# Fourth sum of h ahead of the third's low part in unit 11; the first q as 128 and 384 columns; the last output tile in two pieces

### What does this kernel compute?

```python
# x: (4, 512, 512), ctx: (4, 512, 256), W_up and W_gate: (2048, 512), W_down: (512, 2048)
q = ctx @ Wq.T + bq
k = ctx @ Wk.T + bk
x = x + tanh(g_xattn[0]) * einsum('bln,bmn->blm', layernorm(x), softmax(q @ k.T))
wu, wg, wd = ternary_quant(W_up), ternary_quant(W_gate), ternary_quant(W_down)
z = layernorm(x)
out = x + tanh(g_ffn[0]) * ((silu(z @ wu.T) * (z @ wg.T)) @ wd.T)
```

### What was edited?

In the first attention step the four half projections become k in two pieces of 256 columns and q in pieces of 128 and 384; VectorE adds the bias of the first q piece, and ScalarE adds the others. In unit 11 GpSimd makes S4 before S3's low part, and ScalarE makes S4's high part before the high part of h21 and before unit 12's copy for product 7. In group 1 the products j = 2 are taken in one go at the very end, their last tile as two pieces of 128 columns; VectorE's evictions and SyncE's stores follow the new order.

```diff
--- before.py
+++ after.py
@@ -154,7 +154,7 @@
         HSLOT = {"11": 0, "12": 1, "21": 2, "22": 3}
         G0, G1 = NU, NU + 4
         PART = (1, 5, 6, 3, 7, 2, 4)
-        FIN = [(0, j, t) for t in range(NT) for j in PART] + [(1, j, t) for j in (1, 6, 5, 7, 2, 3, 4) for t in range(NT)]
+        FIN = [(0, j, t) for t in range(NT) for j in PART] + [(1, j, t) for j in (1, 6, 5, 7, 3, 4, 2) for t in range(NT + (j == 2))]
         PLACE = {(12, "11"): (2, 0), (12, "21"): (2, 2), (12, "22"): (2, 4), (12, "S1"): (2, 6),
                  (12, "S2"): (3, 0), (12, "S3"): (3, 2), (12, "S4"): (3, 4), (13, "S2"): (3, 6),
                  (13, "11"): (4, 0), (13, "22"): (4, 2), (13, "S1"): (4, 4), (13, "S3"): (4, 6),
@@ -301,11 +301,20 @@
                 return ps_c[(t + 1) % 2][:, o:o + 256]
             if j in (1, 6, 7, 4):
                 return bank[t][:, 0:256]
-            return bank[(4 if j in (5, 3) else 6) + t // 2][:, (t % 2) * 256:(t % 2 + 1) * 256]
-
-        def fin_rows(j, t):
+            if j == 2:
+                return bank[(6, 7, 4, 5, 6)[t]][:, 0:256 if t < NT - 1 else 128]
+            return bank[4 + t // 2][:, (t % 2) * 256:(t % 2 + 1) * 256]
+
+        def fin_cols(g, j, t):
+
+            if g == 0 or j != 2 or t < NT - 1:
+                return 0, 256
+            return (0, 128) if t == NT - 1 else (128, 256)
+
+        def fin_rows(g, j, t):
             b, c = TARGET[j]
-            return y_tile(b, t)[:, c * 256:(c + 1) * 256]
+            lo, hi = fin_cols(g, j, t)
+            return y_tile(b, min(t, NT - 1))[:, c * 256 + lo:c * 256 + hi]
 
         def cb(n, c):
             return cbuf[c][n % len(cbuf[c])]
@@ -446,12 +455,14 @@
                 sp.wait_ge(d_spill, 16 * 8)
                 sp.dma_start(x_sb[:, b * NT * DM:(b + 1) * NT * DM].rearrange("p (i n) -> p i n", i=NT),
                              x1_dram[b].rearrange("i p n -> p i n")).then_inc(d_re[b], 16)
-            for j in (7, 2, 3, 4):
+            for j in (7, 3, 4, 2):
                 b, c = TARGET[j]
-                for t in range(NT):
+                for t in range(NT + (j == 2)):
+                    lo, hi = fin_cols(1, j, t)
+                    row = min(t, NT - 1) * P
                     sp.wait_ge(s_ef, fin_done(1, j, t))
-                    sp.dma_start(out[2 + b, t * P:(t + 1) * P, c * 256:(c + 1) * 256], fin_rows(j, t)).then_inc(d_out, 16)
-            sp.wait_ge(d_out, 16 * 4 * NT)
+                    sp.dma_start(out[2 + b, row:row + P, c * 256 + lo:c * 256 + hi], fin_rows(1, j, t)).then_inc(d_out, 16)
+            sp.wait_ge(d_out, 16 * (4 * NT + 1))
 
 
         @block.gpsimd
@@ -579,12 +590,15 @@
                 if k > 0:
                     hold(pool, s_slo["S2"], k)
                 pool.tensor_tensor(sum_f32("S2"), h_of(n, "22"), sum_f32("S3"), ALU.subtract).then_inc(s_sh["S2"], 1)
-                low_s(n, "S3")
+                if n != G1 - 1:
+                    low_s(n, "S3")
                 hold(pool, s_mul["21"], n + 1)
                 hold(pool, s_sh["S2"], k + 1)
                 if k > 0:
                     hold(pool, s_slo["S4"], k)
                 pool.tensor_tensor(sum_f32("S4"), h_of(n, "21"), sum_f32("S2"), ALU.subtract).then_inc(s_sh["S4"], 1)
+                if n == G1 - 1:
+                    low_s(n, "S3")
                 low_s(n, "S4")
 
 
@@ -602,7 +616,7 @@
                 if b == 0 and i == 0:
                     pe.wait_ge(s_k0, 2)
                     pe.wait_ge(s_q0, 1)
-                elif b == 0 and i == 2:
+                elif b == 0 and i == 1:
                     pe.wait_ge(s_qk, 2)
                 elif i == 0:
                     pe.wait_ge(s_qk, b * 2 + 2)
@@ -645,18 +659,15 @@
             pe.wait_ge(s_ones, 1)
             for _ in range(NWARM):
                 pe.matmul(ps_pt[1][:, 0:P], ones[:, :], ones[:, :], start=True, stop=True)
-            halves = ((ps_q, ps_x[0]), (ps_k, ps_x[1]))
+            pieces = ((1, ps_k, 0, 2 * P), (1, ps_x[1], 2 * P, 4 * P), (0, ps_q, 0, P), (0, ps_x[0], P, 4 * P))
             pe.wait_ge(d_first[0], 16)
-            for j in range(2):
-                for m in (1, 0):
-                    pe.matmul(halves[m][j][:, 0:2 * P], first_sb[:, 0, (1 - m) * P:(2 - m) * P],
-                              first_sb[:, 0, (j + 1) * 2 * P:(j + 2) * 2 * P], start=True, stop=False)
+            for m, at, lo, hi in pieces:
+                pe.matmul(at[:, 0:hi - lo], first_sb[:, 0, (1 - m) * P:(2 - m) * P],
+                          first_sb[:, 0, 2 * P + lo:2 * P + hi], start=True, stop=False)
             pe.wait_ge(d_first[1], 16)
-            for m in (1, 0):
-                for j in range(2):
-                    pe.matmul(halves[m][j][:, 0:2 * P], first_sb[:, 1, (1 - m) * P:(2 - m) * P],
-                              first_sb[:, 1, (j + 1) * 2 * P:(j + 2) * 2 * P], start=False, stop=True)\
-                        .then_inc(s_proj0, 1)
+            for m, at, lo, hi in pieces:
+                pe.matmul(at[:, 0:hi - lo], first_sb[:, 1, (1 - m) * P:(2 - m) * P],
+                          first_sb[:, 1, 2 * P + lo:2 * P + hi], start=False, stop=True).then_inc(s_proj0, 1)
             for i in range(NT):
                 energy(0, i)
             pe.wait_ge(d_qk, 16)
@@ -816,12 +827,13 @@
                     pe.wait_ge(ready, count)
                     if j >= 4:
                         pe.wait_ge(s_tw, 4 * g + 4)
-                side = j in (5, 2, 3) and g == 1
+                side = j in (5, 3) and g == 1
+                at, end = fin_cols(g, j, t)
                 for u in units:
                     k = (u - G0) % 4
-                    cols = down_t(g, w)[:, k, :] if j >= 4 else down_td(g, *w)[:, k, :]
+                    cols = down_t(g, w)[:, k, :] if j >= 4 else down_td(g, *w)[:, k, at:end]
                     for lo in range(2):
-                        ins = pe.matmul(fin_bank(g, j, t), hidden(u, c, lo, t), cols,
+                        ins = pe.matmul(fin_bank(g, j, t), hidden(u, c, lo, min(t, NT - 1)), cols,
                                         start=first and u == units[0] and lo == 0 and not (side and t % 2 == 1),
                                         stop=last and u == units[-1] and lo == 1, skip_group_check=True)
                 if last:
@@ -886,9 +898,6 @@
             for t in range(NT):
                 pe.wait_ge(s_ef, fin_done(1, 1, t))
                 final(1, 6, t, ends, False, False)
-            pe.wait_ge(s_mul["21"], NN)
-            for t in range(NT):
-                final(1, 2, t, ends, True, False)
             for t in range(NT):
                 final(1, 6, t, (n,), False, True)
             for t in range(NT):
@@ -897,13 +906,16 @@
                 pe.wait_ge(s_ef, fin_done(1, 6, t))
                 final(1, 7, t, ends + (n,), False, True)
             for t in range(NT):
-                final(1, 2, t, (n,), False, True)
-            for t in range(NT):
                 pe.wait_ge(s_ef, fin_done(1, 5, t | 1))
                 final(1, 3, t, ends + (n,), False, True)
             for t in range(NT):
                 pe.wait_ge(s_ef, fin_done(1, 7, t))
                 final(1, 4, t, ends + (n,), False, True)
+            pe.wait_ge(s_mul["21"], NN)
+            for t in range(NT + 1):
+                if t > 1:
+                    pe.wait_ge(s_ef, fin_done(1, 3, 1) if t == 2 else fin_done(1, 3, 3) if t == 3 else fin_done(1, 2, 0))
+                final(1, 2, t, ends + (n,), True, True)
 
 
         @block.scalar
@@ -984,10 +996,8 @@
                 act.wait_ge(s_proj0, j + 1)
                 act.activation(k_sb[:, j * 2 * P:(j + 1) * 2 * P], (ps_k, ps_x[1])[j][:, 0:2 * P], ACT.Identity,
                                bias=bqk_sb[:, 1:2]).then_inc(s_k0, 1)
-            act.wait_ge(s_proj0, 3)
-            act.activation(q_sb[:, 0:2 * P], ps_q[:, 0:2 * P], ACT.Identity, bias=bqk_sb[:, 0:1]).then_inc(s_q0, 1)
             act.wait_ge(s_proj0, 4)
-            act.activation(q_sb[:, 2 * P:], ps_x[0][:, 0:2 * P], ACT.Identity, bias=bqk_sb[:, 0:1]).then_inc(s_qk, 2)
+            act.activation(q_sb[:, P:], ps_x[0][:, 0:3 * P], ACT.Identity, bias=bqk_sb[:, 0:1]).then_inc(s_qk, 2)
             exp_row(0, 0)
             exp_row(0, 1)
             norm_p(0, 0)
@@ -1267,6 +1277,7 @@
             high_s(n, "S2")
             high_s(n, "S3")
             silu(n + 1, "11")
+            high_s(n, "S4")
             high_h(n, "21")
             for n in range(G1, NN):
                 t = n - G1
@@ -1282,9 +1293,7 @@
                     copy_1(n)
                     high_s(n - 1, "S4")
                     silu(n, "11")
-                if n == G1:
-                    high_s(n - 1, "S4")
-                else:
+                if n > G1:
                     copy_u2(n)
                 high_h(n, "11")
                 silu(n, "12")
@@ -1367,6 +1376,9 @@
                 hold(dve, s_th, t_done(n, blk))
```

(9 more changed lines are left out.)

### What does the profiler show before the change?

How to read it: one execution, slowest core, us unless ns; L and a number is a source line. 1 busy time by engine, 2 the same in 40 slices (tenths; PEclk the granted TensorE clock), 3 DMA queues, 4 the chain that set the end, 5 groups by cost and what they waited for, 6 DMA issues and landing times.

```text
span 396.4 us, 5948 instructions
## 1 busy us (share of the span) xinstructions
PE 391.6 (99%) x1912; PEld 207.1 (52%) x1912; DVE 309.6 (78%) x455; ACT 267.1 (67%) x361; POOL 152.0 (38%) x189
## 2 busy tenths in 40 slices
PE   8999999999999999999999999999999999999997
PEld 6555545554444444444444444444445565656886
DVE  0576578988899986879797875786869989798965
ACT  3885898889778686869788863746376666654400
POOL 0234244657985013222347002435347546271000
PEclk9999999999999999999999999999999999999999
DMA  8999949499500030030009633041500000000005
GB/s 291 412 418 403 369 152 238 140 261 233 124 38 2 2 106 2 0 107 0 1 2 223 119 72 67 4 182 53 179 8 2 0 2 1 2 0 2 0 29 187
DMA packets 43039, 43.91 MB, mean 111 GB/s; under 512 B 30976, under 2 KB 33024, under 8 KB 40960
## 3 DMA queue, kind: packets, MB, share of 16 engines
q1 hardware_dynamic: 43008, 43.53, 35.2%
HBM read 29.89 MB, written 6.29 MB: 91 GB/s over the span
## 4 chain that ended last, share of the span: by engine, by line
PE 93%; issue 2%; ACT 1%; POOL 1%; DVE 1%; DMA 1%; POOLq 0%; ACTq 0%; DVEq 0%
PE pair L707 22%; PE pair L709 22%; PE pair L781 14%; PE pair L636 14%; PE pair L824 12%; PE pair L611 4%; PE pair L597 3%; PE pair L622 2%; DMA xf<-in_first 1%; DVE xf L1455 1%; PE pair L652 1%; POOL xf L587 0%; POOL xf L577 0%; DVE xf L1445 0%; POOL early L564 0%
## 5 line engine op out<-in xcount | busy, mean ns | idle before, releaser
L707 PE MATMUL pair<-xb_hi,w_sb 128*128 128x512 f16 x448 | 169.8, 379 | 0.0
L709 PE MATMUL pair<-xb_lo,w_sb 128*128 128x512 f16 x448 | 169.8, 379 | 0.0
L707 PEld LDWEIGHTS pair<-xb_hi,w_sb 128*128 128x128 bf16 x448 | 43.8, 98 | 51.9 <-ACT xf L1135 0.6
L709 PEld LDWEIGHTS pair<-xb_lo,w_sb 128*128 128x128 bf16 x448 | 43.8, 98 | 51.2 <-issue 0.3
L1086 ACT ACTIVATE xf<-xf,small 128x512 f32<-128x512 f32 x48 | 34.5, 719 | 51.5 <-DVE xf L1450 31.8
L636 PE MATMUL pair<-sh,xt_sb 128*128 128x512 f32 (+2 forms) x160 | 57.4, 508 | 0.0
L781 PE MATMUL pair<-x_sb,sh 128*128 128x512 bf16 x256 | 56.6, 379 | 0.0
L1455 DVE SCALAR_TENSOR_TENSOR xf<-xf,small 128x512 f32<-128x512 f32 x48 | 40.7, 849 | 8.6 <-ACT xf L1086 8.5
L636 PEld LDWEIGHTS pair<-sh,xt_sb 128*128 128x128 f32 x160 | 28.0, 190 | 26.2 <-issue 22.0
L781 PEld LDWEIGHTS pair<-x_sb,sh 128*128 128x128 f16 x256 | 25.0, 98 | 30.3 <-DVE c L1455 0.4
L501 POOL TENSOR_TENSOR w_sb<-w_sb 128x512 bf16<-128x512 bf16 x8 | 9.6, 1197 | 63.7 <-ACT w_sb L958 63.7
(11 more groups left out here) (162 smaller groups left out, 651.6 us busy)
## 6 DMA issues: line engine op xcount, KB each, us to landing
w_sb<-in_wugT SPq DMA_DIRECT2D x8, 1024.0 KB, 10.9
xt_sb<-in_xT SPq DMA_DIRECT2D x16, 256.0 KB, 5.5
x_sb<-in_x SPq DMA_DIRECT2D x4, 1024.0 KB, 9.7
xf<-in_wdT SPq DMA_DIRECT2D x4, 1024.0 KB, 6.7
xt_sb<-in_wdT SPq DMA_DIRECT2D x4, 1024.0 KB, 5.0
x_dram<-x_sb SPq DMA_DIRECT2D x8, 256.0 KB, 2.8
out<-x_sb SPq DMA_DIRECT2D x8, 256.0 KB, 2.0
x_sb<-x_dram SPq DMA_DIRECT2D x2, 1024.0 KB, 5.6
```

The lines of the kernel that those rows point to most:

```text
L707: pe.matmul(dst[:, m * 512:(m + 1) * 512], w[:, o:o + P], hi[:, k], start=start and k == 0, stop=False, skip_group_check=not start)
L709: last = pe.matmul(dst[:, m * 512:(m + 1) * 512], w[:, o:o + P], lo[:, k], start=False, stop=k == 1, skip_group_check=not start)
```

### What were the times without the change?

| | |
|---|---|
| median of 3 runs | 398.91 us (398.44 to 399.5) |
| the profiled execution | 398.19 us, its span 396.4 us |
| TensorE (PE) busy | 391.6 us, 99% of the span |
| VectorE (DVE) busy | 309.6 us, 78% |
| ScalarE (ACT) busy | 267.1 us, 67% |
| GpSimd (POOL) busy | 152.0 us, 38% |
| the chain that ended last, by engine | PE 93%, issue 2%, ACT, POOL, DVE and DMA 1% each |
| busy in 0 to 20 us | PE 18.64, DVE 6.19, ACT 12.20 us |
| busy in 290 to 370 us | PE 79.18, DVE 70.84, ACT 48.38, POOL 37.95 us |
| granted TensorE clock | 1.00 of full speed |

### What was expected?

TensorE was taken to bound the kernel, busy 391.6 of 396.4 us. Unit 11 -0.55, start -0.3 and end +0.25 sum to -0.6 us, giving 398.3 us, range 397.4 to 399.0.

### What happened to the run time?

New time over old: 0.9976, so close to no change.

The changed kernel took 398.07 us (median of 13 runs, 397.66 to 398.99); the kernel before took 399.10 us in the 13 runs beside it. The ratio is 0.9976 with a 95% interval of 0.9967 to 0.9986: 0.96 us less (0.56 to 1.3), inside the forecast range and on the forecast side.

The account below looks back on a forecast made before the run.

Parts of the forecast that it names:

- the forecast side: Whole kernel: faster, by 0.6 us; chances 0.22 faster by over 0.3%, 0.75 within 0.3%, 0.03 slower.
- Unit 11: Before j = 3: TensorE's 0.98 us wait for S4's low part goes; later ScalarE copy delays product 4; 0.55 us kept.
- the wait itself: In unit 11, TensorE stands still until S4's low part is there: 0.82 us by the record, 0.98 by usual pace.
- The start: First attention step: VectorE's 128-column q starts energy 0 near 7.6 us, energy 1 about 0.3 us earlier; 0.3 us gained.
- The end: Last tile: two pieces cost TensorE 0.5 us more, eviction saves about 0.15 us, store about 0.1; net 0.25 us lost.
- The moved filler: Group 1: moving all of j = 2, 24 filler matmuls, to the very end costs nothing, as operands were ready long before.

### Why was the prediction right in sum, and where a step missed?

**The main cause, as measured.** Of the 0.96 us that the change saved, the unit 11 part carries nearly all: with it alone the kernel took 0.9977 of the time before (0.9965 to 0.9989), with the whole change 0.9976. TensorE had stood still before the group-0 down product j = 3 until GpSimd had made S4's low part; with S4 made ahead of S3's low part it no longer waits there. GpSimd had been idle for 1.52 us until S3's high part was there, and S4's sum now fills that time.

**Unit 11: right in mechanism, one term probably too small.** The prediction was that 0.98 us go and 0.55 us are kept, because ScalarE's copy for product 7 starts one step later, VectorE's additions with it, and product 4 then waits. The trace shows just that: the first wait gone, 0.36 us more between j = 3 and product 4, 0.62 us kept. With the unit 11 part alone, but S4's high part behind that copy, the 0.36 us shrank to 0.05 us, and the kernel took 0.9969 of the time before. The term that looks too small is the wait itself: it was read from one trace as 0.98 us, but measured 0.98 us in two traces and 1.56 us in two others, according to whether VectorE or GpSimd was held back when both began within 0.04 us. With the mean, 1.27 us, the kept part would be 0.91 us; 0.92 us were measured for this part alone, with an interval of 0.44 to 1.40 us. So that the wait is longer in some executions is shown by the traces, and how often it is, is not.

**The start: right in size, not in its steps.** 0.3 us were forecast from a q of 128 columns that VectorE makes beside ScalarE's second k copy: the first energy tile would start 0.43 us earlier, and the second would then wait for the 384-column copy. There was no such wait; the eight energy matmuls follow each other in 3.67 us as before, and all 0.26 us are gained ahead of the first. From the second half of the projection to the first energy matmul the traces show 1.85 us instead of 2.11, so 0.26 us, and with the old q put back in the changed kernel it was 2.11 us again and the ratio 0.9982 instead of 0.9976. The new q alone came out at 1.0012 (0.9997 to 1.0027), so the timings by themselves neither prove nor size it.

**The end: the step that failed.** The prediction said that each 128-column piece of the last tile costs 0.7 us of TensorE, since it loads its weights again and a load takes 98 ns, so that the end loses 0.25 us net. The 98 ns are the duration of a load, not its pace. The 16 matmuls of the two pieces, each with a load of its own, started 0.055 us apart and took 0.89 us, and the 8 of the undivided tile took 0.87 us. The Trainium skill, "TensorE: Matmul & The Clock Gate", section "Back-to-back issue gap", has two figures for 128 columns, about 81 ns per matmul sustained with weight loads and about 56 ns for the isolated gap between matmuls. This trace, with a weight load for each matmul, differs from the first and agrees with the second, and the measurement decides. The savings that were forecast on the other side, 0.15 us for the last eviction and 0.1 us for its store, did not come through either: the eviction is 0.13 us shorter (0.35 instead of 0.48 us), but from the last matmul's modelled end to the end of the span it stayed 2.67 us. VectorE stands still for 0.10 us between the two evictions, and SyncE is still issuing the first piece's store, 394.66 to 395.09 us, when the second piece is ready at 395.01 us; its issue starts at 395.13 us. With the whole end alone the kernel took 0.9998 of the time before.

**The moved filler: right.** That j = 2 could leave its place ahead of j = 6's last part without a new wait was forecast. From product 4 of unit 12 to the end of the span the changed kernel took 85.4 us (311.81 to 397.2) as before (311.04 to 396.4), and the end alone cost nothing.

The sum was -0.55 - 0.3 + 0.25 = -0.6 us. By the two traces it is -0.62 - 0.26 + 0.0 = -0.88 us, and the timings say -0.96 us (0.56 to 1.3). The forecast fell short by 0.36 us, and the loss at the end that did not come is 0.25 us of it; the two errors, this one and the wait in unit 11, do not offset each other, and the range was wide enough to hold both.

### What carries over to other kernels?

Where the wait that ends last is for one of several results of a busy engine, move that result's whole chain ahead, but look at what the moved step pushes back on the engine in the middle: here 0.52 us of ScalarE work, placed one copy too early, gave back 0.36 of the 0.98 us, and behind that copy it gave back 0.05. An engine that stands idle for one input may have another result to make meanwhile. A wait read from one trace can be one of two values where two engines start together; it is worth reading the same stretch in a second trace. And a gain at the last store counts only if the stores' issues do not queue behind each other.

### What did the runs show that was not expected?

**Two engines in each other's way, by a few hundredths of a microsecond.** Ahead of j = 3, VectorE's low part of h21 took 0.68 us and GpSimd's low part of S4 1.72 us in two traces, 1.67 and 1.15 us in two others, with starts at most 0.04 us apart in all four. The Trainium skill, "SBUF — State Buffer", section "Who interferes with whom", says that VectorE and GpSimd share a pair of ports, held by one of them for a whole instruction while the other blocks, and that a VectorE instruction with two inputs in SBUF contends for it with a GpSimd instruction that reads SBUF. By that rule the one that comes first wins and the other is longer by the wait. The traces agree in that only one of the two is longer, VectorE by 1.0 us (0.68 to 1.67) or GpSimd by 0.6 us (1.15 to 1.72). The recorded starts alone do not name the winner: GpSimd's is the earlier one each time, by 35 and 41 ns where VectorE was held back and by 23 and 28 ns where GpSimd was. A similar pair meets near 151 us. There the kernel with the unit 11 part alone and the one with S4's high part later have the same code up to that point, and still came out both ways, each time with the engine held back that is recorded as the later one; first the one kernel, then the other:

```profile
150.41 1.16 POOL L512 TENSOR_TENSOR w_sb<-w_sb 128x512 bf16<-128x512 bf16 x1
150.52 1.59 DVE L1457 SCALAR_TENSOR_TENSOR xf<-xf,small 128x512 f32<-128x512 f32 x1 [0.86 <-ACT xf L1089]
```

```profile
151.72 0.75 DVE L1457 SCALAR_TENSOR_TENSOR xf<-xf,small 128x512 f32<-128x512 f32 x1 [0.86 <-ACT xf L1089]
151.81 1.67 POOL L512 TENSOR_TENSOR w_sb<-w_sb 128x512 bf16<-128x512 bf16 x1
```

**The pace of TensorE's first matmuls doubles at different moments.** The first half of the first projection, the same columns, took 1.85 us before, 2.60 us with the new q alone, 2.72 us in the changed kernel with the old q, 3.22 us in the changed kernel and 3.32 us with only the new order at the end. In the long ones the first matmuls of 256 columns start 0.427 us apart and later ones 0.216 us, a ratio of two, as between the 1.2 and 2.4 GHz levels. The profile gives 1.00 as the granted clock of these stretches, so the level is inferred from the pace. TensorE had done the same six warm-up matmuls from 0.97 us on in all of them, and the longest is in a kernel with the old start, so the change does not explain it. "TensorE: Matmul & The Clock Gate" of the Trainium skill, section "Part 1: The HAM clock gate", says that the throttled clock is the default and activity releases it. The pace agrees: the warm-up's matmuls of 128 columns start 0.213 us apart, which is what 256 columns take later. The 1.4 us between the kernel before and the changed one are more than the whole effect of the change. Together with the 0.40 us that the changed kernel's trace lost between the energy and unit 12, at places that the change does not touch, they outweigh what the change saved, and so its profiled span is 0.8 us longer although its median is 1.0 us shorter.
